# Attention on one core: the products of a group of heads in one piece, with fourteen probability slots

### What does this kernel compute?

```python
Q = relu(queries @ Wq.T + bq); K = relu(keys @ Wk.T + bk); V = relu(values @ Wv.T + bv)   # 8 x 512 x 256
scores = einsum('bhqd,bhkd->bhqk', Qh, Kh) / sqrt(16)      # 16 heads
scores = where(key_mask == 0, NEG, scores)                 # keys whose channels sum to 0
scores = where(causal == 0, NEG, scores)                   # lower triangle of 512 x 512
attn = softmax(scores) * query_mask
out = einsum('bhqk,bhkd->bhqd', attn, Vh)                  # heads side by side: 512 x 256
out = out + queries
out = gamma * (out - mean) / (std + EPS) + beta            # std with ddof=1
```

### What does the change do?

The products of a group are issued in one piece of 1280 columns for each of four heads, in front of them one wait for all five exponentials of the group; the piece stands behind the transposed scores of j = 0 of the next group. The probabilities get 14 slots (seven steps) in place of 10 (five steps), used in a ring. ScalarE's copy of `ps_o` stands behind the exponential of j = 1 instead of j = 0. The side jobs of steps 13 and 14, O 2 and KM, change places.

```diff
-        10: ("V", 2), 11: ("M", 0), 12: ("V", 3), 13: ("O", 2), 14: ("KM", 0), 15: ("K", 1), 17: ("Q", 1), 19: ("O", 3)}
+        10: ("V", 2), 11: ("M", 0), 12: ("V", 3), 13: ("KM", 0), 14: ("O", 2), 15: ("K", 1), 17: ("Q", 1), 19: ("O", 3)}
...
-PV_AFTER = {2: 0, 4: 1, 0: 2}
-PV_STEPS = 3
-PV_STEP_OF = (0, 0, 1, 1, 2)
+P_RING = 7
...
-def product_tiles(step):
-
-    if step == 0:
-        return [(0, S, [(r, 0) for r in range(4)])]
-    if step == 1:
-        return [(1, S - P, [(4 + r, 0) for r in range(4)]), (3, P, [(4 + r, S - P) for r in range(4)])]
-    return [(2, 2 * P, [(8 + r % 2, r // 2 * 2 * P) for r in range(4)])]
+def product_tiles(n):
+
+    slot = [2 * ((n * GROUP_STEPS + i // 2) % P_RING) + i % 2 for i in range(2 * GROUP_STEPS)]
+    return [(0, S, [(slot[r], 0) for r in range(4)]),
+            (1, S - P, [(slot[4 + r], 0) for r in range(4)]),
+            (3, P, [(slot[4 + r], S - P) for r in range(4)]),
+            (2, 2 * P, [(slot[8 + r % 2], r // 2 * 2 * P) for r in range(4)])]
...
-        probs = sb("probs", [P, 2 * GROUP_STEPS, S], F32)
+        probs = sb("probs", [P, 2 * P_RING, S], F32)
...
-                if n >= GROUP_STEPS:
-
-                    group = n // GROUP_STEPS - 1
-                    act.wait_ge(pv_done, group * PV_STEPS + PV_STEP_OF[j % GROUP_STEPS] + 1)
-                slot = 2 * (j % GROUP_STEPS)
+                if n >= P_RING:
+
+                    act.wait_ge(pv_done, (n - P_RING) // GROUP_STEPS + 1)
+                slot = 2 * (n % P_RING)
...
-                        if j % GROUP_STEPS == 0 and j > 0:
+                        if j % GROUP_STEPS == 1 and j > 1:
                             copy_output(b, j // GROUP_STEPS - 1)
-                    if j == 0 and t >= 1:
+                    if j == 1 and t >= 1:
                         copy_output(t - 1, GROUPS - 1)
...
+            def products(b, group):
+                n = b * GROUPS + group
+                if group == 0:
+                    pe.wait_ge(v_op_ready, 2 * (b + 1))
+                if n == 0:
+                    pe.wait_ge(read["Q"], 1)
+                else:
+                    pe.wait_ge(o_copied, n)
+                pe.wait_ge(p_ready, (n + 1) * GROUP_STEPS)
+                for k, (tile, w, four) in enumerate(product_tiles(n)):
                     for r, (slot, c) in enumerate(four):
                         last = mm(ps_o[r * VC:(r + 1) * VC, S - w:S], v_op[b % 2][:, tile, 4 * group + r, :],
-                                  probs[:, slot, c:c + w],
-                                  start=(tile == 0), stop=(step == PV_STEPS - 1), skip_group_check=True)
+                                  probs[:, slot, c:c + w], start=(k == 0), stop=(k == NT - 1), skip_group_check=True)
                 last.then_inc(pv_done, 1)
 
             def products_after(b, j):
 
-                step = PV_AFTER.get(j % GROUP_STEPS)
-                if step is None:
-                    return
-                n = b * GROUPS + j // GROUP_STEPS - (step == 2)
-                if n >= 0:
-                    products(n // GROUPS, n % GROUPS, step)
+                n = b * GROUPS + j // GROUP_STEPS - 1
+                if j % GROUP_STEPS == 0 and n >= 0:
+                    products(n // GROUPS, n % GROUPS)
...
-                        products(B - 1, GROUPS - 1, 2)
+                        products(B - 1, GROUPS - 1)
```

More of the change, by code:

```diff
@@ L442, in values @@
                 if b >= 2:
-                    pool.wait_ge(pv_done, (b - 1) * GROUPS * PV_STEPS)
+                    pool.wait_ge(pv_done, (b - 1) * GROUPS)
                 g.tensor_tensor(v_op[b % 2][:, :, :, 0:DH],
@@ L520, in copy_output @@
                 n = b * GROUPS + i
-                act.wait_ge(pv_done, (n + 1) * PV_STEPS)
+                act.wait_ge(pv_done, n + 1)
                 if n >= 2:
```

### What did one profiled run look like?

How to read it: one execution, slowest core, us unless ns; L and a number is a source line. 1 busy time by engine, 2 the same in 40 slices (tenths; PEclk the granted TensorE clock), 3 DMA queues, 4 the chain that set the end, 5 groups by cost and what they waited for, 6 DMA issues and landing times.

```text
span 480.0 us, 9697 instructions
## 1 busy us (share of the span) xinstructions
PE 391.8 (82%) x3752; PEld 208.2 (43%) x3752; DVE 317.3 (66%) x647; ACT 243.7 (51%) x321; POOL 199.9 (42%) x172
## 2 busy tenths in 40 slices
PE   2803378799999989999999999999999997988750
PEld 1401144355555554545454545454545453543320
DVE  0202186366958995899589958985799589875316
ACT  0500111465566566656665666566656564665641
POOL 8520013315442439243925292529261924053150
PEclk9965595799999999999999999999999997997785
DMA  6579959498638853986297729871888174010002
GB/s 181 139 97 187 197 108 180 128 180 160 117 111 189 158 124 112 212 144 159 94 223 150 160 85 218 158 166 61 231 151 180 44 163 67 4 45 4 1 1 88
DMA packets 33550, 62.13 MB, mean 129 GB/s; under 512 B 4800, under 2 KB 11616, under 8 KB 33504
## 3 DMA queue, kind: packets, MB, share of 16 engines
q1 hardware_dynamic: 31808, 57.05, 55.7%
q0 software_dynamic: 1008, 3.67, 2.2%
q10 hardware_dynamic: 688, 0.79, 0.5%
HBM read 39.19 MB, written 20.99 MB: 125 GB/s over the span
## 4 chain that ended last, share of the span: by engine, by line
PE 42%; DVE 25%; issue 10%; DMA 9%; ACT 5%; POOL 4%; SPq 4%; DVEq 0%; POOLq 0%; ACTq 0%
PE ps_side L782 10%; PE ps_o L866 9%; DVE block_max L641 9%; PE ps_s L818 8%; PE ps_t L843 7%; SPq L294 3%; ACT probs L517 3%; DVE mean L702 3%; DMA scratch_K<-parts_k 2%; DVE squares L700 2%; DMA ctxT_sb<-in_ctxT 2%; PE ps_t L849 2%; PE ps_s L824 2%; PE ps_side L775 2%; PE ps_side L797 2%
## 5 line engine op out<-in xcount | busy, mean ns | idle before, releaser
L641 DVE TENSOR_REDUCE block_max<-ps_s 128x8 f32<-128x1024 f32 x160 | 193.1, 1219 | 99.9 <-PE ps_s L824 99.0
L517 ACT ACTIVATE probs<-ps_t 128x1024 f32<-128x1024 f32 x160 | 163.8, 1023 | 111.1 <-PE ps_t L849 110.9
L818 PE MATMUL ps_s<-stack_K,stack_Q 53*128 53x384 f32 (+3 forms) x512 | 83.1, 384 | 24.5 <-issue 14.2
L843 PE MATMUL ps_t<-stack_Q,stack_K 55*128 55x384 f32 (+3 forms) x512 | 81.4, 376 | 15.5 <-ACT probs L517 11.8
L866 PE MATMUL ps_o<-probs,v_op 128*32 128x512 f32 (+3 forms) x1024 | 93.1, 460 | 0.1
L818 PEld LDWEIGHTS ps_s<-stack_K,stack_Q 53*128 53x128 f32 x512 | 42.3, 192 | 89.8 <-issue 54.4
L466 POOL TENSOR_TENSOR acc<-acc,base 128x256 f32<-128x256 f32 x32 | 23.2, 726 | 93.5 <-DVE acc L684 92.0
L428 POOL TENSOR_TENSOR parts_k<-proj_k,parts_k 128x512 fp32r<-128x512 f32 x14 | 17.9, 1279 | 90.8 <-ACT parts_k L541 90.7
L843 PEld LDWEIGHTS ps_t<-stack_Q,stack_K 55*128 55x128 f32 x512 | 42.8, 195 | 27.5 <-ACT probs L517 22.8
L782 PE MATMUL ps_side<-ctxT_sb,wk_sb 128*128 128x512 f32 x60 | 34.5, 704 | 23.3 <-DMA ctxT_sb<-in_ctxT 13.8
L849 PE MATMUL ps_t<-triangle,select 64*128 64x128 bf16 (+1 forms) x640 | 43.9, 216 | 0.0
(11 more groups left out here) (99 smaller groups left out, 439.0 us busy)
## 6 DMA issues: line engine op xcount, KB each, us to landing
stack_K<-scratch_K SPq DMA_DIRECT2D x96, 128.0 KB, 4.5
stack_Q<-scratch_Q SPq DMA_DIRECT2D x96, 128.0 KB, 4.5
scratch_K<-parts_k SPq DMA_DIRECT2D x16, 512.0 KB, 4.0
scratch_Q<-parts_q SPq DMA_DIRECT2D x16, 512.0 KB, 5.9
ctxT_sb<-in_ctxT SPq DMA_DIRECT2D x8, 512.0 KB, 4.6
x_sb<-in_x SPq DMA_DIRECT2D x8, 512.0 KB, 7.2
xT_sb<-in_xT SPq DMA_DIRECT2D x7, 512.0 KB, 6.7
out<-y POOLq DMA_DIRECT2D x7, 512.0 KB, 3.4
```

The lines of the kernel that those rows point to most:

```text
L517: nc.scalar.activation(probs[:, slot:slot + 2, :], ps_t[:], ACT.Exp, scale=SCALE).then_inc(p_ready, 1)
L641: v.tensor_reduce(dst, ps_s[n % 2][:].rearrange("p b (c k) -> p (b c) k", k=P), AX.X, ALU.max)\
L818: mm(banks[:, s, c:c + w], q_s[rows, pair, tile * P:(tile + 1) * P], k_s[rows, pair, 0:w], start=(k == 0), stop=False, skip_group_check=True)
L843: mm(ps_t[:, s, c:c + w], k_s[rows, pair, tile * P:(tile + 1) * P], q_s[rows, pair, S - w:S], start=(k == 0), stop=False, skip_group_check ...
```

### How fast was the old version?

| | before |
|---|---|
| time, median of 3 runs | 480.65 us (480.22 to 481.49) |
| the profiled execution: its time / its span | 481.74 us / 480.0 us |
| TensorE (PE) busy | 391.8 us, 82% of the span |
| VectorE (DVE) busy | 317.3 us, 66% |
| ScalarE (ACT) busy | 243.7 us, 51% |
| GpSimd (POOL) busy | 199.9 us, 42% |
| products (L866, PE) busy | 93.1 us in 1024 matmuls |
| exponentials (L517, ACT) | 163.8 us in 160, 1023 ns each |
| row maxima (L641, DVE) | 193.1 us in 160, 1219 ns each |
| mean granted TensorE clock | 0.912 of full speed |

### Faster or slower?

Change in run time: +12.4%.

| | before | after |
|---|---|---|
| time, median | 480.44 us (4 runs, 476.35 to 481.49) | 538.54 us (4 runs, 536.70 to 542.54) |
| ratio to before | | 1.124, 95% interval 1.115 to 1.133 |
| the profiled execution: its time / its span | 481.74 / 480.0 us | 542.54 / 540.8 us |
| mean granted TensorE clock | 0.912 | 0.845 |
| TensorE (PE) busy | 391.8 us | 419.5 us |

The change made the kernel 12% slower. No matmul and no VectorE instruction was added, and yet both engines were busy for longer. A run over 1.5% above the fastest of its kernel counts as slow and stays out of comparisons.

What follows compares the result with a forecast made beforehand. TensorE and VectorE were taken to alternate as the bound in steady batches. Seven batches losing 14 us and the last 2 to 3 more, less a third, on 480.44 us gave 491 us, range 478 to 500.

Steps and rivals of the forecast that it cites:

- What one piece of products saves against three: Products of each group: 2.29 us for one piece in place of 2.57, saving 0.28 us a group, 1.1 us a batch.
- Steps 3 and 18, left with nothing but scores: Transposed scores have one PSUM buffer, exponential spaces them 1.73 us; about 1.0 us of work between, 0.7 us lost twice.
- 0.36 us behind the mask transpose, where 0.45 were forecast: Scores behind the mask transpose: TensorE's wait for the exponential still leaves 0.45 us lost.
- The output transposes follow VectorE closer, put at 0.3 us: Output transposes on TensorE: they stand closer behind VectorE's work, costing 0.3 us.
- Step 3, where VectorE's long stretch begins, comes 2.0 us later, and VectorE hands that on: Whole groups ahead of step 3 delay its scores by 2.0 us; VectorE passes on all; seven batches lose 14 us.
- A third of the sum taken off, as VectorE's backlog may shrink: Whole kernel: the summed loss of the batches is cut by a third, since VectorE's backlog may shrink.
- The last batch, 2 to 3 us more: End of the kernel: the final group waits for its whole 2.29 us piece, 2 to 3 us more.

### Why was the prediction wrong?

It had the direction, at 0.72, and missed the size: 491 us with a range to 500, against 538.5. The main cause of the measured time is the granted clock of TensorE, of which the prediction had no term. The products used to stand between the transposes of the output and the next user of the same buffer, and covered the time in which VectorE reads it. With them moved, TensorE waits there, 1.31 us in step 0 and 2.11 us in step 10 of a batch (20 steps), and behind each of these waits its clock was at half (1.2 GHz) for most of the next 6.6 and 7.3 us (mean granted clock 0.56), which the whole piece of products then ran through. Idle matmuls, whose result nobody uses, put into these two waits with no wait removed, took a steady batch from 58.05 to 52.14 us, where it had been 48.73 before the change, and the kernel from 538.5 to 518.7 us; more of them in the last batch took it to 506.9 us (503.7 to 514.1). So 32 of the 58 us, 24 to 35 by its single runs, came back by nothing but keeping TensorE busy. Useful work put back at the same places, 512 of the 1280 columns of a piece, brought 45 us back, to 493.8 us.

The Trainium skill ("TensorE: Matmul & The Clock Gate", section "What's actually happening") says that the clock follows how busy TensorE has been of late, and names two states of it, full and half. The trace agrees on the levels, 2.29 us against 4.42 us for the same piece, and on the direction, by the runs with idle matmuls.

Point by point:

- **What one piece of products saves against three.** Forecast: 2.29 us in place of 2.57. Measured: 2.29 us, where the clock is full. That step held, but behind the two waits the piece took 3.5 to 3.9 us.
- **Steps 3 and 18, left with nothing but scores.** Forecast: 0.7 us lost in each, as TensorE waits for the exponential. Measured: TensorE idles 0.70 us in front of the transposed scores behind each of them, and 0.36 us behind the mask transpose, where 0.45 were forecast.
- **The output transposes follow VectorE closer, put at 0.3 us.** This is the step that failed. The waits for VectorE's reading of the transposed output were 1.31 us in step 0, where there had been none, and 2.11 us in step 10, where there had been 0.82: 2.6 us a batch in place of 0.3. And the prediction priced a wait by its length, where the clock behind it costs more than the wait. One batch of the changed kernel in which the clock stayed full took 51.74 us, the next ones 57 to 58. In step 0 the moved products are not the whole reason for the wait: a small VectorE instruction ahead of the reading, 0.17 us before, took 1.14 us there, while an instruction of GpSimd ran. Over six batches it took 0.69 to 1.29 us, and the wait, 0.87 to 1.47 us, was always 0.17 or 0.18 us longer than it. At its old length that makes a wait of about 0.35 us (an estimate); whether the clock had then stayed full, no run tried.
- **Step 3, where VectorE's long stretch begins, comes 2.0 us later, and VectorE hands that on.** With the clock kept full by idle matmuls step 3's scores came 21.8 us after those of step 15, before the change 20.0: 1.8 us later. But the batch grew by 3.4 us, not by 2.0. 1.8 us of VectorE's time is new: the small instruction of step 19, ahead of the reading that step 0 waits for, and one in step 5 with 0.97 us in place of 0.14, each ending with an instruction of GpSimd that now ran at the same time. The second lies in VectorE's run up to the reading that step 10 waits for. How much of the 3.4 us they are wasn't tried by itself.
- **A third of the sum taken off, as VectorE's backlog may shrink.** TensorE's waits for VectorE's row maxima did shrink, from 9.1 to 6.5 us over the steady part, but 2.6 us are little beside a loss of 9.3 us in each steady batch.
- **The last batch, 2 to 3 us more.** From the last scores to the end it took 10 us more. With idle matmuls there it took 2.9 us more, at a mean granted clock of 0.88 against 0.67. That this fits the forecast doesn't show its reason, a last piece that nothing covers: the kernel before had this stretch at 0.71, so that the two times are not at one clock.

The slots have no part in it: the kernel before with fourteen slots alone took 480.0 us, no change. What stays open is the stretch from the last transpose of the mask to the last scores, 8 us longer even with all the idle matmuls. About two of the 8 us are the place of the cut, as the mask transpose stands a step earlier (that step took 2.13 us). The stretch still ran in part at half clock, 0.84 on the mean against 0.94 before, but no run took it alone.

### What carries over to other kernels?

Before work is moved out from between two uses of one buffer, read what it covered: here it stood in for the time in which another engine reads that buffer, and the price of a wait there was not the wait alone but the clock behind it, 5.9 us of the 9.3 us that a steady batch lost. Look at the granted clock of the batch, not of the whole run, and keep TensorE supplied through the waits that can't be avoided, above all just before its longest piece. Whether the clock is the cause is told by a cheap experiment: put useless matmuls into the wait and see whether the kernel gets faster.

### What was not expected of the hardware?

- Added work made the kernel faster, by 20 us with 76 more matmul instructions, and by 32 us with more in the last batch.
- The same wait of 2.1 us was followed by half clock in one batch and by full clock in another of the same run. In the changed kernel itself, waits of 0.87 and 2.11 us in one batch (51.74 us) left the clock full, and 1.31 and 2.11 us in the later ones did not.
- A VectorE instruction on 4 or 8 elements a partition took 0.97 or 1.14 us while a GpSimd instruction of 1.28 us ran, and ended with it. The Trainium skill ("GPSIMD Engine Reference", section "Specifications") says that GpSimd shares its SBUF interfaces with VectorE, so that some kinds of VectorE's instructions collide with it; the end times agree to 0.04 us. Row maxima, which read PSUM, kept their 1.22 us throughout.
